# One software pipeline over the three blocks of a decoder's last layer

## The diff under test

The three stage functions of each engine (`lin3_*`, `mem3_*`, `bit3_*`) are replaced by one function for each engine (`last_*`). It runs through G + 3 = 7 slots, unrolled. In slot k, group k is in linear attention up to its scores, group k - 1 finishes linear attention and goes through memory attention and the quantisation behind it, group k - 2 is in the feed-forward block, and the last one or two sequences of group k - 3 leave that block. The steps themselves are those of before, cut into small pieces and put into a fixed order for each engine. PSUM is divided: banks 0 and 1 for linear attention, 2 and 3 for memory attention, 4 to 7 for the feed-forward block, in which gate shares its two banks with the transposed inner product and up shares its own with down. Some buffers move into weight tiles that are no longer in use. The two norms of linear attention become one, with a single root of a combined expression. The sigmoid becomes a tanh with the factor 0.5 moved into the mask and an added 1. The output is stored in four parts, each when its group is done. Nine loads of layer 1 count on one semaphore instead of four, to free semaphores.

```diff
-        NORMS = [2, 2, 1, 1, 1, 1, 1, 1, 1, 2, 1, 1]
+        NORMS = [2, 2, 1, 1, 1, 1, 1, 1, 1, 1, 1, 1]
...
+        LIN_Q = KC * GB * T
+        lin_q = W_B[:, 0:LIN_Q].rearrange("p (c j t) -> p c j t", c=KC, j=GB)
+        lin_k = W_B[:, LIN_Q:2 * LIN_Q].rearrange("p (c j t) -> p c j t", c=KC, j=GB)
+        lin_g = W_C[:, 0:LIN_Q].rearrange("p (c j t) -> p c j t", c=KC, j=GB)
+        lin_s = W_A[:, W3_N:W3_N + GB * T].rearrange("p (j t) -> p j t", j=GB)
...
+        mem_h = LATE[:, W3F_N:W3F_N + GB * D].rearrange("p (j d) -> p j d", j=GB)
+        mem_hT = LATE[:, W3F_N + GB * D:W3F_N + 2 * GB * D].rearrange("p (c j t) -> p c j t", c=KC, j=GB)
...
+        SLOTS3 = G + 3
...
+        def when(step, g, *args):
+            if 0 <= g < G:
+                step(g, *args)
+        def last_load(sp):
+            sp.wait_ge(S["x_done"], B * 7)
+            sp.dma_start(W_A[:, 0:W3_N], w3).then_inc(S["w23_loaded"], 16)
+        def last_loads(sp):
             sp.wait_ge(S["x_done"], B * 9)
+            sp.dma_start(mem_mask, mem_in[0].rearrange("b t -> (b t)").partition_broadcast(P)).then_inc(S["masks_loaded"], 16)
             sp.dma_start(raw, w3f).then_inc(S["w3f_loaded"], 16)
...
+        def last_store(sp):
+            for g in range(G):
+                some = slice(g * GB, (g + 1) * GB)
+                sp.wait_ge(S["x_done"], B * 9 + g * GB + GB)
+                sp.dma_start(out[:, some, :], x[:, some, :]).then_inc(S["out_stored"], 16)
+            sp.wait_ge(S["out_stored"], 16 * G)
...
+            def lin_gated(g, m):
+                dve.wait_ge(S["lin_psum"], lin_event(g, "o0" if m == 0 else "o1"))
+                dve.wait_ge(S["lin_act"], lin_acted(g, "g0" if m == 0 else "g1"))
+                dve.scalar_tensor_tensor(flat(lin_o[:, m]), flat(lin_g[:, m]), 1.0, ps[:, 1 - m, :], ALU.add, ALU.mult)\
+                    .then_inc(S["lin_ready"], 1)
+            def lin_added(g, pair):
+                dve.wait_ge(S["lin_psum"], lin_event(g, "out0" if pair == 0 else "out1"))
+                add_to_x(dve, g, pair, bank2(1 - pair)).then_inc(S["lin_ready"], 1)
...
+            for k in range(SLOTS3):
+                when(lin_gated, k - 1, 0)
+                when(lin_gated, k - 1, 1)
+                when(weighted, k - 3, 3)
+                when(lin_stats, k)
+                when(added, k - 3, 2)
+                when(lin_added, k - 1, 0)
+                when(clipped, k - 3, 3)
+                when(lin_norm, k)
+                if k == 0:
+                    memory_bias()
+                when(inner_product, k - 2, 0)
+                when(quantised, k - 3, 3)
+                when(lin_added, k - 1, 1)
+                if k == 1:
+                    scales()
+                when(mem_stats, k - 1)
+                when(weighted, k - 2, 0)
+                when(mem_norm, k - 1)
+                when(clipped, k - 2, 0)
+                when(added, k - 3, 3)
+                when(quantised, k - 2, 0)
+                when(inner_product, k - 2, 1)
+                when(mem_scaled, k - 1)
+                when(weighted, k - 2, 1)
+                when(added, k - 2, 0)
+                if k == 1:
+                    ternary(0)
+                when(mem_weights, k - 1)
+                when(clipped, k - 2, 1)
+                when(inner_product, k - 2, 2)
+                when(mem_added, k - 1, 0)
+                when(mem_added, k - 1, 1)
+                when(quantised, k - 2, 1)
+                when(bit_stats, k - 1)
+                if k == 1:
+                    ternary(1)
+                when(weighted, k - 2, 2)
+                when(bit_norm, k - 1)
+                when(added, k - 2, 1)
+                when(clipped, k - 2, 2)
+                when(bit_scaled, k - 1)
+                when(inner_product, k - 2, 3)
+                when(quantised, k - 2, 2)
+                when(lin_masked, k)
+                when(bit_quantised, k - 1)
+                if k == 1:
+                    ternary(2)
...
+            def lin_gates(g, m):
+                lin_acts(g, f"g{m}", flat(lin_g[:, m]), m, ACT.Tanh, 0.5)
...
+            for k in range(SLOTS3):
+                when(inner_turned, k - 3, 2)
+                when(squared, k - 3, 3)
+                when(bit_turned, k - 2)
+                when(gate, k - 2, 0)
+                when(squared, k - 2, 0)
+                when(inner_turned, k - 3, 3)
+                when(lin_turned, k)
+                when(gate, k - 2, 1)
+                when(lin_queries, k, 0)
+                when(lin_queries, k, 1)
+                when(mem_turned, k - 1)
+                when(inner_turned, k - 2, 0)
+                when(squared, k - 2, 1)
+                when(lin_keys, k, 0)
+                when(lin_keys, k, 1)
+                when(mem_exp, k - 1)
+                when(mem_weights_turned, k - 1)
+                when(gate, k - 2, 2)
+                when(lin_values, k, 0)
+                when(squared, k - 2, 2)
+                when(lin_values, k, 1)
+                when(inner_turned, k - 2, 1)
+                when(lin_gates, k, 0)
+                when(gate, k - 2, 3)
+                when(lin_gates, k, 1)
+                if k == 0:
+                    sums()
...
+            def gates(g, j):
+                n = g * GB + j
+                pe.wait_ge(S["mem_act"], mem_acted(g, "hqT1"))
+                if n == 0:
+                    pe.wait_ge(S["bit_ready"], 1)
+                elif n == 1:
+                    pe.wait_ge(S["bit_gated"], 1)
+                else:
+                    pe.wait_ge(S["bit_inT_ready"], n - 1)
+                wide_product(g, j, 4, gate)
+            def ups(g, j):
+                n = g * GB + j
+                if n == 0:
+                    pe.wait_ge(S["bit_ready"], 2)
+                elif n == 1:
+                    pe.wait_ge(S["bit_in_ready"], 1)
+                else:
+                    pe.wait_ge(S["x_done"], B * 9 + n - 1)
+                wide_product(g, j, 6, up)
...
+            for k in range(SLOTS3):
+                when(lin_sums, k - 1, 0)
+                when(lin_sums, k - 1, 1)
+                when(bit_turn, k - 2)
+                when(downs, k - 3, 2)
+                when(lin_out, k - 1, 0)
+                when(gates, k - 2, 0)
+                when(ups, k - 2, 0)
+                when(lin_out, k - 1, 1)
+                if k == 1:
+                    total()
+                when(inner_turn, k - 3, 3)
+                when(lin_turn, k)
+                when(gates, k - 2, 1)
+                when(downs, k - 3, 3)
+                when(lin_columns, k, 0, 0)
+                when(lin_columns, k, 0, 1)
+                when(mem_turn, k - 1)
+                when(ups, k - 2, 1)
+                when(lin_columns, k, 1, 0)
+                when(inner_turn, k - 2, 0)
+                when(mem_scores, k - 1)
+                when(lin_columns, k, 1, 1)
+                when(gates, k - 2, 2)
+                when(downs, k - 2, 0)
+                when(lin_value_rows, k, 0)
+                when(mem_weights_turn, k - 1)
+                when(ups, k - 2, 2)
+                when(mem_out, k - 1, 0)
+                when(mem_out, k - 1, 1)
+                when(lin_value_rows, k, 1)
+                when(inner_turn, k - 2, 1)
+                when(downs, k - 2, 1)
+                when(lin_columns, k, 2, 0)
+                when(gates, k - 2, 3)
+                when(ups, k - 2, 3)
+                when(lin_columns, k, 2, 1)
+                when(lin_scores, k)
+                when(inner_turn, k - 2, 2)
...
+            def lin_root(g):
+                pool.wait_ge(S["ln_stats"], norms(9, g))
+                pool.tensor_scalar(veps[:, :], mv[:, :, 1], 1.0 + F32_EPS, LN_EPS * F32_EPS, ALU.mult, ALU.add)\
+                    .then_inc(o.sem, o.one())
+                pool.wait_ge(o.sem, o.now())
+                pool.tensor_tensor(rstd[:, :], veps[:, :], half_neg[:, 0:GB], ALU.pow).then_inc(S["ln_rstd"], 1)
...
-            sp.dma_start(W_B[:, 0:W1_N], w1).then_inc(S["w1_loaded"], 16)
-            sp.dma_start(W_C[:, 0:WX1_N], wx1).then_inc(S["wx1_loaded"], 16)
-            sp.dma_start(ctxT[:, :, :, :], ctxT_in).then_inc(S["ctxT_loaded"], 16)
+            sp.dma_start(W_B[:, 0:W1_N], w1).then_inc(S["l1_loaded"], 16)
+            sp.dma_start(W_C[:, 0:WX1_N], wx1).then_inc(S["l1_loaded"], 16)
+            sp.dma_start(ctxT[:, :, :, :], ctxT_in).then_inc(S["l1_loaded"], 16)
```

More of the change, by code:

```diff
@@ L198, in decoder @@
                  "dve_order", "pool_order"]
+        L1_LOADS = 9
         S = {}
@@ L2184, in decoder @@
-        lin_s = take(GB, T)
         lin_o = take(KC, GB, T)
[L2186 to L2294, removed]
+        raw = LATE[:, 0:W3F_N]
+        mem_h = LATE[:, W3F_N:W3F_N + GB * D].rearrange("p (j d) -> p j d", j=GB)
+        mem_hT = LATE[:, W3F_N + GB * D:W3F_N + 2 * GB * D].rearrange("p (c j t) -> p c j t", c=KC, j=GB)
@@ L2379, in mem3_gpsimd @@
-        def mem3_gpsimd(pool, o):
```

(185 more changed lines are left out.)

449 lines of the change are left out of this document (201 added, 248 removed).

## The program it belongs to

```python
def _layernorm(x, axis=-1, eps=1e-05):
    m = jnp.mean(x, axis=axis, keepdims=True)
    v = jnp.var(x, axis=axis, keepdims=True)
    return (x - m) / jnp.sqrt(v + eps)
...
# _L3_attn_ref: linear attention
xn = rms_norm(x)                        # x * rsqrt(mean(x * x) + finfo.eps)
q, k, v = silu(xn @ Wq.T), silu(xn @ Wk.T), silu(xn @ Wv.T)
g = sigmoid(xn @ Wg.T)
# causal, computed in chunks: o[i] = sum over j <= i of (q[i] . k[j]) v[j]
return (o * g) @ Wp.T
...
# _L3_xattn_ref: attention over memory tokens, softmax, rows without a valid token give 0
scores = jnp.einsum('bsd,bmd->bsm', hidden_states, memory_tokens) * scale
...
# _L3_ffn_ref: activations quantised to 8 bits, weights to -1, 0, 1
h = jax.nn.silu(bit_linear(x, w_gate)) * bit_linear(x, w_up)      # 256 -> 1024
h = rms_norm(h, ln_weight)
return bit_linear(h, w_down)                                       # 1024 -> 256
...
x = x + _L3_attn_ref(_layernorm(x, axis=-1), ...)
x = x + _L3_xattn_ref(_layernorm(x, axis=-1), ctx_2048, mask_BxS2_bk0)
x = x + _L3_ffn_ref(_layernorm(x, axis=-1), ...)
```

## Baseline

| | |
|---|---|
| time, median of 3 runs | 2278.0 us (2276.46 to 2278.73) |
| profiled execution, its own time | 2279.33 us |
| its span in the profile | 2277.5 us |
| TensorE busy (matmul) | 1746.3 us (77%) |
| VectorE busy | 1470.7 us (65%) |
| ScalarE busy | 879.4 us (39%) |
| GpSimd busy | 612.3 us (27%) |
| mean granted TensorE clock | 0.854 |

### Profiler output for the unedited kernel

One profiled execution on the slowest core, in us unless ns is written; L12 is line 12 of the kernel. 1 busy time (PEld: TensorE's weight loads), 2 busy tenths in 40 slices (PEclk: granted clock), 3 DMA queues, 4 the chain that ended last, 5 costly groups with the idle time before them and its releaser, 6 DMA issues.

```text
span 2277.5 us, 32900 instructions
## 1 busy us (share of the span) xinstructions
PE 1746.3 (77%) x10998; PEld 1293.5 (57%) x11002; DVE 1470.7 (65%) x2673; ACT 879.4 (39%) x1905; POOL 612.3 (27%) x599
## 2 busy tenths in 40 slices
PE   3673688799986999999999978941269997854554
PEld 2352466467653788887888845731148885643222
DVE  6997568599977555554655567988752233335785
ACT  2330027388863233332333305953124443332343
POOL 0133222233314355443455412311150000011110
PEclk8775799899987899999999989975569998976675
DMA  6000000100000433442433200000010001000000
GB/s 252 0 0 0 5 0 1 45 2 0 0 29 5 114 106 105 112 113 81 113 105 105 58 0 3 1 24 0 1 74 0 0 0 56 0 19 0 0 0 37
DMA packets 25524, 89.09 MB, mean 39 GB/s; under 512 B 5301, under 2 KB 5815, under 8 KB 23415
## 3 DMA queue, kind: packets, MB, share of 16 engines
q1 hardware_dynamic: 25462, 88.31, 12.9%
HBM read 85.16 MB, written 2.62 MB: 39 GB/s over the span
## 4 chain that ended last, share of the span: by engine, by line
PE 62%; DVE 18%; issue 10%; ACT 5%; POOL 3%; DMA 0%; DVEq 0%; POOLq 0%; ACTq 0%; SPq 0%
PE ps L1831 16%; PE ps L1844 8%; PE ps L323 5%; PE ps L1014 5%; PE ps L2131 4%; PE ps L2150 4%; PE ps L1045 3%; PE ps L1023 3%; ACT WORK L1187 2%; PE ps L674 2%; DVE h L253 2%; PE ps L1064 2%; PE ps L2588 2%; PE ps L307 1%; PE ps L1421 1%
## 5 line engine op out<-in xcount | busy, mean ns | idle before, releaser
L1831 PE MATMUL ps<-hT_all,moe_cut 128*128 x1536 | 382.0, 398 | 0.0
L1831 PEld LDWEIGHTS ps<-hT_all,moe_cut 128*128 128x128 f32 x1536 | 282.1, 190 | 62.0 <-issue 3.0
L281 POOL TENSOR_TENSOR veps<-mv,epsilons 128x4 f32<-128x4 f32 x60 | 24.5, 408 | 900.8 <-DVE mv L246 885.4
L1187 ACT ACTIVATE WORK<-WORK 128x64 f32<-128x64 f32 (+1 forms) x896 | 250.3, 361 | 18.1 <-DVE WORK L1102 18.0
L1868 POOL TENSOR_TENSOR moe_cut<-bits,ones 128x512 fp32r<-128x512 f32 (+1 forms) x128 | 138.3, 1081 | 287.1 <-PE ps L1844 197.9
L1844 PEld LDWEIGHTS ps<-moe_cut,moe_in_cut 128*128 128x128 f32 x1536 | 199.7, 188 | 14.0 <-DVE moe_in_cut L1725 2.9
L1844 PE MATMUL ps<-moe_cut,moe_in_cut 128*128 128x256 f32 x1536 | 202.7, 281 | 2.5 <-DVE moe_in_cut L1725 2.5
L1725 DVE TENSOR_TENSOR moe_in_cut<-WORK,moe_in_cut 128x512 fp32r<-128x512 f32 x128 | 143.5, 1121 | 87.9 <-ACT moe_in_cut L1763 87.9
L307 PE MATMUL ps<-const,h 128*128 128x128 f32 x288 | 56.3, 360 | 163.6 <-DVE h L253 131.3
L1014 PE MATMUL ps<-WORK 128*128 128x512 f32 x320 | 169.3, 615 | 11.5 <-POOL WORK L1233 8.9
L1718 DVE TENSOR_TENSOR WORK<-WORK 128x512 f32<-128x512 f32 x128 | 88.6, 692 | 129.5 <-ACT WORK L1761 129.5
(11 more groups left out here) (353 smaller groups left out, 3716.4 us busy)
## 6 DMA issues: line engine op xcount, KB each, us to landing
WORK<-moe_wT SPq DMA_DIRECT2D x128, 256.0 KB, 3.9
bits<-moe_weights SPq DMA_DIRECT2D x64, 384.0 KB, 4.2
WORK<-w_in SPq DMA_DIRECT2D x4, 1024.0 KB, 7.5
LATE<-w3f SPq DMA_DIRECT2D x1, 3072.0 KB, 10.5
ctx<-ctx_in SPq DMA_DIRECT2D x1, 2048.0 KB, 17.8
LATE<-f SPq DMA_DIRECT2D x1, 2048.0 KB, 22.9
ctxT<-ctxT_in SPq DMA_DIRECT2D x1, 2048.0 KB, 30.6
out<-x SPq DMA_DIRECT2D x1, 2048.0 KB, 6.3
```

The costliest lines, as they stand in the source:

```text
L1187: ins = act.activation(row_of, row_of, ACT.Exp, bias=att_max[:, k % 4, a:a + 1])
L1831: ins = pe.matmul(ps[:, bank, :], cut[:, a, first:first + P], hT_parts[b][:, c, bass.ds(at, N)], start=(c == 0 and (a, b) == (0, 1)), stop ...
```

## Timing with the edit

The kernel now needs 4.3% less time.

The changed kernel takes 2180.29 us (median of 4 runs, 2179.26 to 2181.89) against 2277.85 us before: 97.6 us less, a ratio of 0.9571 with a 95% interval of 0.9558 to 0.9585.

The account below looks back on a forecast made before the run. It took VectorE and TensorE, both near 50 us in fixed orders, to bound full slots of 60 us; slots and rest 296 us plus store 4 gave 300 instead of 376, a gain of 76: 2202 us, between 2174 and 2235.

Parts of the forecast that it names:

- nothing is full in the last layer: Last layer before: TensorE busy 23 of 26 us in linear attention, VectorE 11 of 19 in memory attention, 32 of 42 in feed-forward.
- A full slot: Overlapped last layer, all three blocks running: VectorE 53 us less about 3, TensorE about 45 at higher clock; 60 us taken.
- Slot 2: Last layer: counted as one of two full slots, at 60 us.
- Slot 4: Last layer, after the two full slots: an estimate of 52 us.
- the 42 us named for one group's chain: Last layer: one group's own path through memory attention and both norms needs about 42 us.
- The same stretch of 19 us: Kernel before, last layer: a steady group of memory attention takes about 19 us with VectorE busy for 11.
- the 42 us taken for a feed-forward group: Kernel before, last layer: a steady feed-forward group takes about 42 us, VectorE busy 32, TensorE 22, granted clock 0.66.
- VectorE's 50: Full slot: VectorE's 10.4 + 11.2 + 31.7 = 53 us, less about 3 for the second norm; near 50.
- Both engines as limits of a full slot: Full slot: VectorE and TensorE both near 50 us of work, each in a fixed order.
- The higher clock: Full slot: TensorE's 54 us falls to about 45 if wide bf16 matmuls, 538 ns each, gain from a higher clock.
- The way to be slower: Last layer: blocking orders and table reloads give full slots of 90 us, about 2320 us; slower by over 0.2%: 0.03.
- The merged load semaphores cost nothing: Layer 1 loads: merging their semaphores costs nothing, since those transfers end long before layer 1 begins.

## Review

### Why the prediction was right in its mechanism and 22 us too high

**The main cause.** The gain is the overlap of blocks of different groups. With all steps as in the changed kernel but one block at a time, the kernel took 2294.3 us; with memory attention and the feed-forward block overlapped it took 2231.8 us; with linear attention overlapped as well, 2180.3 us. That is 114 us from the schedule alone, with the same instructions. The changed steps without the overlap cost something (2294.3 against 2277.9 us before), probably because they no longer prepare the next group inside a block. The small edits at the edges (one root, the mask loaded early, the output stored in parts), made alone in the kernel before, gave 13 us. So of the 98 us about 13 can be had without overlap, and the other 85 are the overlap less what its steps cost.

**The claim that nothing is full in the last layer** held for the layer as a whole: before, it took 375.1 us with TensorE busy for 215 and VectorE for 209; after, it takes 273.6 with 193 and 188 (57% before and 71% after for TensorE). It was too strong for linear attention, where TensorE was already busy for 23 of a group's 26 us; there it is VectorE that was idle.

**The slots.** The changed layer runs in slots: in each, one group is in linear attention, the next older one in memory attention, and the one before that in the feed-forward block. The prediction put 28, 47, 60, 60, 52 and 39 us for slots 0 to 5, 10 for the rest and 4 for the store, 300 in all. Measured were 26.0, 49.1, 48.8, 53.7, 43.6, 36.4, 13.2 and 2.8 us, 273.6 in all. (The forecast time was 22 us too high and not 26, mainly because the sum starts at 1901.5 us and the layer of the profile after at 1904.7.) The time lies inside the range of 2174 to 2235 us, near its lower end. Slots 0, 1 and 5, the rest and the store were within 3.2 us each. The terms of the sum that failed are the three others:

- A full slot, put at 60 us, took 53.7 (slot 3). The wait on top of the work was well judged; the work was not. TensorE is busy for 45.1 us in it, as forecast, but VectorE for 43.3 and not 50.
- Slot 2 was taken as a second full slot. It is not full: no group is yet in the steps that the last sequences of the feed-forward block leave for the next slot. It has 39.7 us of VectorE's work and takes 48.8 us. That is 11 of the 26 us, 6 of them shared with slot 3.
- Slot 4 was put at 52 us, without a working of its own beside the 42 us named for one group's chain through memory attention and both norms. It took 43.6 us with VectorE busy for 39.4 of them, 90%. So the chain did not come on top of VectorE's work, which is another 8 us.

VectorE's work was put too high because of what the rows of the kernel before held. In its memory attention the four norm operations of the next group run while GpSimd rounds the weights of the feed-forward block, and they take 4.69 us there; with GpSimd done they take 1.38. First two rows of the kernel before, then one of the kernel after:

```profile
2072.26 1.97 POOL L2445 TENSOR_SCALAR LATE<-LATE,st 128x2048 f32<-128x2048 f32 x1
2072.31 4.69 DVE L253 TENSOR_SCALAR h<-x,mv,rstd 128x256 f32 x4 [1.41 <-POOL rstd L283]
```

```profile
1995.00 1.38 DVE L2314 TENSOR_SCALAR LATE<-x,WORK 128x256 f32<-128x256 f32 x4
```

The same stretch of 19 us also holds 1.23 us of VectorE's part in the rounding, and the 42 us taken for a feed-forward group hold one reduction of 1.21 us too many. In the changed kernel GpSimd's rounding all falls into slot 1. Together these three come to 5.7 of the 6.7 us by which VectorE's 50 was too high.

Against this, slot 1 was 2 us longer than forecast. There VectorE stood idle for 5.4 us until GpSimd had rounded the second of the three weight matrices, which nothing needs before slot 2, and its next four norm operations took 4.6 us instead of 1.4, with GpSimd rounding at the same time:

```profile
1971.32 1.23 DVE L2422 TENSOR_SCALAR bits<-LATE 128x2048 bf16<-128x2048 f32 x1 [5.36 <-POOL LATE L2797]
1972.46 4.61 DVE L2314 TENSOR_SCALAR LATE<-x,WORK 128x256 f32<-128x256 f32 x4
```

**Both engines as limits of a full slot** held, with TensorE at 45.1 and VectorE at 43.3 of 53.7 us. The runs with work left out bear it out: with 19.4 us of VectorE's work gone the layer was 8.4 us shorter (GpSimd's work fell with it by 10 us, so VectorE's share is that or less), with 13.8 us of TensorE's gone 10.1 us, with both 16.7 us. In the full slot alone the savings were 2.9, 3.5 and 6.2 us. In a fixed order each engine waits for the other in turn.

**The higher clock.** The prediction let TensorE's work in a full slot fall from 54 to about 45 us if the clock rose, and it was 45.1. The mean granted clock of the layer rose from 0.74 to 0.84, and a wide product of the feed-forward block from 538 to 425 ns. This comes with the overlap: with one block at a time the granted clock was 0.56 in memory attention and 0.69 in the feed-forward block. What the clock alone is worth was not tried, so the 114 us of the schedule hold it, and its share stays open.

**The way to be slower** named in the prediction was full slots of 90 us, because the fixed orders block one another and ScalarE reloads its function tables several times a slot. It did not come: no slot took longer than 53.7 us, and the table loads of ScalarE went down, from 24 to 9 in the layer, not up. Linear attention's gate is now a tanh, which needs no load behind the silu, and steps that only copy no longer carry one; what is left is one load for the exp of each group, one back after it, and the first. This is no large part of the gain: the kernel with the same steps and one block at a time has 9 loads too and took 2294.3 us. The loads after, by the line that follows them:

```profile
L2516 ACT ACT_TABLE_LOAD x4 | 5.1, 1283 | 0.1
...
L2531 ACT ACT_TABLE_LOAD x3 | 3.8, 1283 | 0.1
L2494 ACT ACT_TABLE_LOAD x2 | 2.6, 1283 | 0.0
```

**The merged load semaphores cost nothing** stands as far as the profiles go: with them, stage 8 ended between 1900.0 and 1907.5 us over six kernels, without them at 1902.4 and 1901.9; a cost of 1 or 2 us would not show.

### What to carry to other kernels

When stages each leave two engines a third or more idle and the groups are independent, run block n of group g beside block n + 1 of group g - 1, and size each slot by the busy time of its fullest engine plus some 10 to 20% (39.4 of 43.6 us, 45.1 of 53.7 us here). Take that busy time from a stretch in which no other engine slows the work down, as GpSimd's rounding did here. Count what each slot really holds: the first overlapped slots lack the tails, and the full case may occur only once with four groups. Keep work that serves a later slot (here the weight rounding) out of the fixed order of an engine that others wait for, or place it where its input is surely ready.

### What the runs showed of the hardware

GpSimd's small operations on 128 x 4 values took 0.20 us alone and 1.09 us beside a VectorE multiplication of two SBUF operands of 1024 columns, and three of those of 1.09 us (at 1992.79, 2017.61 and 2043.86 us) each begin within 0.2 us of the start of such an operation, the first of them here:

```profile
1966.05 0.20 POOL L2779 TENSOR_TENSOR WORK<-WORK,epsilons 128x4 f32<-128x4 f32 x1 [19.91 <-DVE WORK L2309]
...
1992.63 1.19 DVE L2387 TENSOR_TENSOR WORK<-WORK,wide 128x1024 f32<-128x1024 f32 x1
1992.79 1.09 POOL L2779 TENSOR_TENSOR WORK<-WORK,epsilons 128x4 f32<-128x4 f32 x1 [5.21 <-DVE WORK L2309]
```

The groups of GpSimd show it as well, first the kernel after, then the one with that multiplication left out:

```profile
L2779 POOL TENSOR_TENSOR WORK<-WORK,epsilons 128x4 f32<-128x4 f32 x8 | 6.9, 866 | 85.9 <-DVE WORK L2309 85.9
```

```profile
L2777 POOL TENSOR_TENSOR WORK<-WORK,epsilons 128x4 f32<-128x4 f32 x8 | 1.6, 201 | 84.6 <-DVE WORK L2309 84.6
```

Each of these eight stands in the path of a norm, so the multiplication can cost more than its own 1.21 us.

The other way round, four VectorE operations on 128 x 256 values took 4.61 and 4.69 us beside GpSimd's rounding of 128 x 2048 values and 1.38 us without it (rows above).

TensorE did four wide bf16 products in 1.03 us in the full slot, at a granted clock of 1.00 in that stretch. In the feed-forward block before, eight of them took 3.48 us, at a clock near its lower level of 1.2 GHz (0.53 granted):

```profile
2050.64 1.03 PE L2671 MATMUL ps<-bits,WORK 128*128 128x512 bf16 x4
```

```profile
2199.11 3.48 PE L2588 MATMUL ps<-bits,WORK 128*128 128x512 bf16 x8 [2.53 <-DVE WORK L2478]
```

The two stretches by window, first after, then before:

```profile
2050.60:2051.50 0.90, 0.90 (x7) 0.51 (x5) 0.00 (x0) 0.90 (x2) 0.00 (x0) 1.00 0.18 55
```

```profile
2199.10:2202.60 3.50, 3.48 (x8) 1.03 (x8) 2.30 (x2) 1.14 (x2) 1.77 (x2) 0.53 0.00 0
```

Just before the eight of 3.48 us TensorE had been idle for 2.5 us; before the four of 1.03 us it had worked for over 9 us with no idle time that the trace lists. The Trainium skill, page "TensorE: Matmul & The Clock Gate", section "What's actually happening", says that the low clock is the state at rest and that sustained work releases it; both rows agree. A short wait alone does not bring the low clock back: in the same slot, after 1.5 us of idle time at 2034.7 us, four such products took 1.04 us.

A table load on ScalarE took 1.28 us, and the next activation began 0.02 us later, the last one having ended 0.02 us before it:

```profile
2004.15 0.60 ACT L2494 ACTIVATE W_B<-ps 128x512 f32<-128x512 f32 x1 [1.01 <-PE ps L324]
2004.77 1.28 ACT L2516 ACT_TABLE_LOAD   x1
2006.07 0.40 ACT L2516 ACTIVATE WORK<-WORK 128x128 f32<-128x128 f32 x1
```

The Trainium skill, page "ScalarE: Activation LUTs", section "What ACT_TABLE_LOAD costs", gives 1283 ns for the load, as here, and about 1380 ns more for a drain. No such drain shows in these rows, so a switch of tables is to be counted at 1.3 us in this kernel.
